# Causal zeros on the exponentials instead of a mask product: a GpSimd affine select in the first attention, with changes to the routing and to the second attention's entry

### Which function is being tuned?

```python
h = _L0_tok_ref(x, ...)                       # 8 sequences of 512 tokens, 192 channels
h = h + _L0_attn_ref(_layernorm(h), ...)
h = h + _L0_ffn_ref(_layernorm(h), ...)       # top 2 of 8 experts
h = h + _L1_attn_ref(_layernorm(h), ...)
h = h + _L1_ffn_ref(_layernorm(h), ...)       # top 2 of 8 experts
# inside _L0_attn_ref, q and k after the rotary embedding:
att = jnp.einsum('bhqd,bhkd->bhqk', q, k) * (1.0 / math.sqrt(D))
att = jnp.where(causal[None, None], att, -jnp.inf)
att = jax.nn.softmax(att, axis=-1)
y = jnp.einsum('bhqk,bhkd->bhqd', att, v)
```

### Which lines change?

In the first attention the identity product is gone, with its tile `behind`. GpSimd sets the exponentials of keys behind the query to zero by `affine_select`, eight calls for each quad, each on the diagonal blocks of two heads (128 partitions x 256 elements), in place. `weigh_values`, and all that comes behind it, stands two steps later and waits for these calls. The norm stands eight steps earlier, and that of the first sequence is done by VectorE. In the second attention two barriers and the memsets between them move into the engines' programs, the first sequence's norm goes to VectorE, and the entry's norm, scale and residual are joined into two fused operations for each tile. In the dispatch the marked token numbers go from GpSimd to ScalarE, the counts of eight tiles become one product in place of eight, and the second layer's logits are made with the router's weights as the stationary side and then turned.

```diff
-        book(b + 25, "G", Q)
+        book(b + 27, "G", Q)
...
-    first, last = -66, SEQ_STEPS * (BATCH - 1) + 82
+    first, last = -74, SEQ_STEPS * (BATCH - 1) + 84
...
+                def hide_later_keys(Q, heads, j):
+                    pool.wait_ge(s["exp_done"], STEPS * Q + T * heads.stop)
+                    at = Q % 2 * QH * HEAD
+                    blocks = probs[:, at:at + QH * HEAD].rearrange("p (i c) -> p i c", i=QH)[
+                        :, heads.start:heads.stop, SEG[j]:SEG[j] + P]
+                    nc.gpsimd.affine_select(blocks, blocks, [[0, len(heads)], [1, P]], ALU.is_ge, 0.0, base=0,
+                                            channel_multiplier=-1).then_inc(s["masked"], 1)
...
+                    if (Q := quad_at(n, 17)) is not None:
+                        for j in range(2):
+                            hide_later_keys(Q, range(2, QH), j)
                     if (Q := quad_at(n, -46)) is not None:
                         rotate(Q)
                     if (Q := quad_at(n, -45)) is not None:
                         low_part(Q)
-                    if (q := seq_at(n, -66)) is not None:
-                        normalize(q)
+                    for j in range(T):
+                        if (Q := quad_at(n, 9 + j)) is not None:
+                            hide_later_keys(Q, range(0, 2), j)
+                    if (Q := quad_at(n, 20)) is not None:
+                        for j in range(2, T):
+                            hide_later_keys(Q, range(2, QH), j)
+                    if (q := seq_at(n, -74)) is not None:
+                        root(q)
+                        if q:
+                            normalize(q)
...
                                      qs[0:ROW + 1, Q % SLOTS, place_of(i), j * P:SEQ], start=True,
-                                     stop=False)
-                    nc.tensor.matmul(cols_ps[:, n % 2, j * P:(j + 1) * P], const["ident_r"][:, :], behind[:, :],
-                                     start=False, stop=True).then_inc(s["turned_in_psum"], 1)
+                                     stop=True).then_inc(s["turned_in_psum"], 1)
...
                     pe.wait_ge(s["exp_done"], STEPS * (Q + 1))
+                    pe.wait_ge(s["masked"], 2 * T * (Q + 1))
...
-                    if (Q := quad_at(n, 20)) is not None:
+                    if (Q := quad_at(n, 22)) is not None:
                         weigh_values(Q)
... (second attention)
-        nc.all_engine_barrier()
-        for at in (0, HALF):
-            nc.vector.memset(minus[at:at + 1, :].bitcast(F32), -1.0)
-        nc.all_engine_barrier()
...
+                        nc.vector.scalar_tensor_tensor(rows, rows, mv3[:, t, 0:1], w["gamma"][:, :],
+                                                       ALU.subtract, ALU.mult).then_inc(s["centred3"], 1)
...
+                        nc.vector.scalar_tensor_tensor(rows, rows, rstd3[:, t:t + 1], z[:, t, :],
+                                                       ALU.mult, ALU.add).then_inc(s["hid_done"], 1)
... (dispatch)
-                    nc.gpsimd.tensor_tensor(
-                        numbered_mark[:, c % 2, :, :], tile_mark[:, c % 2, :, :],
-                        const["token"][:, g * G:(g + 1) * G].unsqueeze(2).broadcast_to([P, G, COLS]),
-                        ALU.mult).then_inc(s["tile_marked"], 1)
...
+                    for i in range(G):
+                        at = g * G + i
+                        ins = nc.scalar.activation(numbered_mark[:, c % 2, i, :], tile_mark[:, c % 2, i, :], ACT.Copy,
+                                                   scale=const["token"][:, at:at + 1])
+                    ins.then_inc(s["tile_marked"], 1)
...
+                            ins = nc.tensor.transpose(lg, lT[:, q % 2, tok], const["ident"][0:E, 0:E])
...
+                    nc.tensor.matmul(ps_c[:, own.start * E:own.stop * E], before[:, :],
+                                     both[:, own, :].rearrange("p t e -> p (t e)"), start=False, stop=False)
                     for t in range(r * G, (r + 1) * G):
-                        nc.tensor.matmul(ps_c[:, t * E:(t + 1) * E], before[:, :], both[:, t, :], start=False, stop=False)
```

More of the change, by code:

```diff
@@ L92, in first_attention @@
             book(b - 42 + 2 * t, "V", (q, t))
[L93 to L96, removed]
+        book(b + 61, "Y", (q, 0))
+        book(b + 62, "Y", (q, 1))
+        book(b + 65, "O", (q, 0))
+        book(b + 67, "O", (q, 1))
     BANKS = 3
@@ L208, in low_weights, with first_norm @@
                                             ALU.subtract).then_inc(s["qkv_lo"], 1)
+                def first_norm():
+                    dve.wait_ge(s["rstd_done"], 2)
+                    for t in range(T):
+                        for to, channels in ((0, slice(0, DIM)), (DIM, slice(CA, DIM))):
+                            width = channels.stop - channels.start
+                            nc.vector.tensor_scalar(xn[:, t, to:to + width], hid[:, t, channels],
+                                                    mv[:, t, 0:1], rstd[:, t:t + 1], ALU.subtract, ALU.mult
+                                                    ).then_inc(s["norm_done"], 1)
                 def prepare():
@@ L215, in prepare @@
                     nc.vector.memset(y[:, :, DIM:2 * P], 0.0).then_inc(s["prepared"], 1)
[L216 to L219, removed]
+                    dve.wait_ge(s["prepared"], 3)
                     nc.vector.memset(y[:, :, DIM:DIM + 1], 1.0).then_inc(s["prepared"], 1)
-                    nc.vector.tensor_scalar(behind[:, :], behind[:, :].bitcast(F32), -MASKED, None, ALU.mult
-                                            ).then_inc(s["prepared"], 1)
-                    dve.wait_ge(s["prepared"], 7)
+                    dve.wait_ge(s["prepared"], 4)
                 def moments(q):
@@ L316, in _ @@
                         row_max(n + AHEAD)
-                    if (q := seq_at(n, -74)) is not None and q:
+                    if (q := seq_at(n, -82)) is not None and q:
                         scale_rows(q)
@@ L330, in _ @@
                         low_weights()
+                        first_norm()
                         prepare()
                     for half in range(2):
-                        if (q := seq_at(n, 66 + half)) is not None:
+                        if (q := seq_at(n, 68 + half)) is not None:
                             leave_stats(q, range(2 * half, 2 * half + 2))
-                    if (q := seq_at(n, 68)) is not None:
+                    if (q := seq_at(n, 70)) is not None:
                         leave_moments(q)
-                    if seq_at(n, 74) == BATCH - 1:
+                    if seq_at(n, 76) == BATCH - 1:
                         leave_last(BATCH - 1)
@@ L342, in _, with root @@
             def _(pool):
-                def normalize(q):
+                def root(q):
                     pool.wait_ge(s["moments_done"], T * (q + 1))
@@ L351, in normalize @@
                                             ).then_inc(s["rstd_done"], 1)
+                def normalize(q):
                     pool.wait_ge(s["rstd_done"], 2 * q + 2)
-                    if q:
-                        wait_filled(pool, ("X", (q - 1, 0)))
-                        wait_filled(pool, ("X", (q - 1, 1)))
+                    wait_filled(pool, ("X", (q - 1, 0)))
+                    wait_filled(pool, ("X", (q - 1, 1)))
                     for t in range(T):
@@ L423, in _ @@
                             copy_ones(q)
-                    if (q := seq_at(n, 69)) is not None:
+                    if (q := seq_at(n, 71)) is not None:
                         leave_root(q)
                     for t in range(T):
-                        if (q := seq_at(n, 74 + t)) is not None and q < BATCH - 1:
+                        if (q := seq_at(n, 76 + t)) is not None and q < BATCH - 1:
                             leave_norm(q, range(t, t + 1))
@@ L508, in _ @@
                         keep_maxima(Q)
-                    if (Q := quad_at(n, 21)) is not None:
+                    if (Q := quad_at(n, 23)) is not None:
                         copy_group(Q)
@@ L563, in _ @@
                         place_stacks(Q)
-                    if (q := seq_at(n, 66)) is not None:
+                    if (q := seq_at(n, 68)) is not None:
                         keep_rows(q)
-                    if (q := seq_at(n, 80)) is not None:
+                    if (q := seq_at(n, 82)) is not None:
                         send_rows(q)
@@ L672, in _ @@
                         pe.wait_ge(s["qkv_lo"], 4)
-                        pe.wait_ge(s["prepared"], 7)
+                        pe.wait_ge(s["prepared"], 4)
                         pe.wait_ge(s["ones_set"], 2)
@@ L798, in partial_moments @@
                 def partial_moments(q, ts):
-                    dve.wait_ge(s["hid_done"], q + 1)
+                    dve.wait_ge(s["hid_done"], T * q + ts.stop)
                     for t in ts:
@@ L883, in entry_norm, with entry_finish @@
```

(95 more changed lines are left out.)

18 lines of the change are left out of this document (6 added, 12 removed).

### What did one profiled run look like?

One profiled execution on the slowest core, in us unless ns is written; L12 is line 12 of the kernel. 1 busy time (PEld: TensorE's weight loads), 2 busy tenths in 40 slices (PEclk: granted clock), 3 DMA queues, 4 the chain that ended last, 5 costly groups with the idle time before them and its releaser, 6 DMA issues. The chain is left out here.

```text
span 2111.0 us, 32147 instructions
## 1 busy us (share of the span) xinstructions
PE 1857.6 (88%) x10326; PEld 1307.8 (62%) x10326; DVE 1308.3 (62%) x3141; ACT 773.2 (37%) x1496; POOL 1046.7 (50%) x820
## 2 busy tenths in 40 slices
PE   3888888897778954999999999999996879999997
PEld 2666666674666743455555565555555767777776
DVE  3655555661568644788888989888763454444443
ACT  3344444454124322544444444454531012222221
POOL 5444444311153425867767686766551144444443
PEclk9899999998679986999999999999997579999999
DMA  3222222223222321000001000000003212222222
GB/s 92 54 57 62 64 61 69 61 54 118 42 65 73 91 65 38 9 20 13 27 12 31 22 25 22 18 9 9 9 16 157 84 23 37 39 38 37 37 39 25
DMA packets 80770, 96.27 MB, mean 46 GB/s; under 512 B 21117, under 2 KB 65570, under 8 KB 79587
## 3 DMA queue, kind: packets, MB, share of 16 engines
q1 hardware_dynamic: 58196, 63.35, 10.5%
q0 software_dynamic: 21648, 30.69, 7.5%
q10 hardware_dynamic: 768, 0.20, 0.0%
HBM read 48.05 MB, written 26.87 MB: 35 GB/s over the span
## 5 line engine op out<-in xcount | busy, mean ns | idle before, releaser
L244 DVE CUSTOM_DVE_ANT_0 a_junk<-a_scores,attn0.causal_wide 128x128 f32<-128x128 f32 (+3 forms) x384 | 180.7, 487 | 177.0 <-PE a_scores L634 176.1
L1007 POOL TENSOR_TENSOR c_sums<-c_sums,c_probs 128x1024 f32<-128x1024 f32 x96 | 229.7, 2392 | 120.8 <-ACT c_probs L1084 118.6
L1084 ACT ACTIVATE c_probs<-c_turned 128x1024 f32<-128x1024 f32 x192 | 197.0, 1026 | 227.5 <-PE c_turned L1243 227.5
L815 DVE TENSOR_REDUCE c_nmax<-c_scores 128x2 f32<-128x1024 f32 x192 | 230.7, 1201 | 63.4 <-PE c_scores L1229 61.6
L438 ACT ACTIVATE a_probs<-a_turned 128x512 f32<-128x512 f32 (+3 forms) x384 | 162.8, 441 | 206.7 <-PE a_turned L648 200.5
L1634 POOL DMA_INDIRECT out<-ffn_y,ffn_order x71 | 112.9, 1590 | 194.5 <-ACT ffn_y L1741 188.4
L1625 POOL DMA_INDIRECT ffn_x<-ffn_src,ffn_order x142 | 137.3, 967 | 121.4 <-DVE ffn_weight L1691 86.0
L841 DVE RECIPROCAL c_den<-c_den 128x128 f32<-128x128 f32 x192 | 179.3, 938 | 14.4 <-ACT c_den L1122 14.2
L1267 PE MATMUL c_y_ps<-c_probs,c_v 128*64 128x512 f32 x768 | 184.1, 600 | 0.2 <-ACT c_y L1124 0.2
L1670 DVE COPY ffn_mxTa<-ffn_mxT_ps 128x128 f32<-128x128 f32 x142 | 41.2, 290 | 212.6 <-PE ffn_mxT_ps L1762 212.6
L634 PE MATMUL a_scores<-a_k_stack,a_q_stack 97*128 97x128 f32 (+3 forms) x384 | 149.4, 395 | 14.7 <-DVE a_nmax L244 8.0
(11 more groups left out here) (291 smaller groups left out, 4396.1 us busy)
## 6 DMA issues: line engine op xcount, KB each, us to landing
ffn_y<-ffn_y SPq DMA_DIRECT2D x71, 96.0 KB
a_k_stack<-a_hi SPq DMA_DIRECT2D x48, 128.0 KB
a_q_stack<-a_hi SPq DMA_DIRECT2D x96, 64.0 KB
ffn_src<-hid SPq DMA_DIRECT2D x16, 384.0 KB, 3.2
ffn1.up<-in_L_up SPq DMA_DIRECT2D x1, 4608.0 KB, 28.4
a_k_stack<-a_lo SPq DMA_DIRECT2D x24, 128.0 KB
a_q_stack<-a_lo SPq DMA_DIRECT2D x48, 64.0 KB
ffn_acc<-hid SPq DMA_DIRECT2D x8, 384.0 KB, 2.6
```

Source lines behind the costliest of these rows:

```text
L244: nc.vector.tensor_tensor_reduce(junk[:, m % 2, 0:(q + 1) * P], rows_ps[:, m % 2, 0:(q + 1) * P], w["causal_wide"][:, (T - 1 - q) * P:T * ...
L815: nc.vector.tensor_reduce(nmax[:, u % 2, t:t + T + 1:T], rows_ps[:, :, :], AX, ALU.max).then_inc(s["max_done"], 1)
L1007: nc.gpsimd.tensor_tensor(total, before, probs[:, u % 2, j, :, :], ALU.add).then_inc(s["summed"], 1)
L1084: nc.scalar.activation(probs[:, u % 2, j, :, :], cols_ps[:, :, :], ACT.Exp, scale=D1 ** -0.5).then_inc(s["exp_done"], 1)
```

### How fast was the old version?

| what | before |
|---|---|
| median of 3 runs | 2114.12 us (2112.88 to 2119.43) |
| the profiled execution: its time, its span | 2113.23 us, 2111.0 us |
| busy over the span: PE, DVE, ACT, POOL | 1857.6, 1308.3, 773.2, 1046.7 us |
| mean granted TensorE clock, share of full speed | 0.929 |
| stretch 100 to 560 us (460 us): PE, DVE, ACT, POOL busy | 400.12, 243.39, 205.59, 154.82 us |
| stretch 1000 to 1500 us (500 us, second attention): PE, POOL busy | 490.94, 352.82 us |
| stretch 1620 to 1670 us (50 us, second dispatch): PE busy | 50.00 us |

### What happened to the run time?

Change in run time: -0.57%.

The changed kernel takes 2106.66 us (median of 7 runs, 2101.89 to 2107.80) beside 2118.53 us for the kernel before (7 runs): a ratio of 0.9943 with an interval of 0.9921 to 0.9965. It is faster by 0.6%, where 89 us or 4% had been forecast.

A forecast was written before the change was run, and what follows sets the result against it. TensorE sets the first attention's pace, but the selects make GpSimd the bound or close to it; 64 us gained there plus 25 us elsewhere make 89 us, giving 2025 us, range 1970 to 2085 us.

The forecast's parts named there:

- 64 from the first attention: First attention: of up to 129 us removed from TensorE, GpSimd's added load leaves a gain of about 8 x 8 us.
- the bound of GpSimd: First attention: 192 selects, 236 us, raise GpSimd to some 49 us a sequence, making it the bound or close.
- an estimate of 1.2 us: First attention: time of one 256-element affine select on GpSimd, taken from the slope of the norm's operations.
- Each mask product takes 242 ns from the engine that sets the pace, 93 us in all: First attention: removing the mask product from each of 384 steps saves TensorE 93 us.
- The earlier norm removes a wait of 5.2 us seven times, 36 us: First attention: TensorE's wait for the norm, once in each sequence, goes seven times, saving 36 us.
- Elsewhere 25 us: Outside the first attention: dispatch marking 12 us, merged counts some 8, second attention's entry without barriers about 5.
- The marking: Dispatch: on ScalarE a chunk takes about 2 us, not 2.76; 8 chunks in two layers give 12 us.
- the merged counts: Dispatch: counts of eight tiles joined into one product give some 8 us.
- Slower if a select costs 2.5 us: First attention: GpSimd needs about 80 us a sequence, some 190 us longer, total about 2280 us; chance of slower 0.10.

The follow-up runs named there:

- the first four runs: From the changed kernel: first attention undone, neither selects nor products, products beside selects, last selects before the rotary sum; 2068.10, 2056.45, 2098.79, 2068.14 us.

### Why was the prediction right on the side and wrong on the size?

The forecast was 2025 us, 89 us less: 64 from the first attention, 25 from the rest. Measured were 12 us less, on the side forecast. The main cause is that the first attention became longer: with the first attention of before put back and all else changed, the kernel takes 2068.10 us, so the new one costs 38.6 us. That cost comes from where two GpSimd instructions stand. With the last two selects of each quad moved ahead of the rotary sum, and nothing else touched, the kernel takes 2068.14 us, not 2106.66: 38.5 us less. The traces show how: TensorE stood still for 1.3 us before a quad's value products, because these selects came behind a sum, a cast on ScalarE and a subtraction, and then did the 32 products in 3.98 us, mostly at 1.2 GHz, where they had taken 2.36 us at 2.4 GHz. With the two selects moved, the waits before the value products from 100 to 480 us, 23.4 us, are gone, and the value products fill 80 us in all, not 100; TensorE's wait for exponentials grew from 35.8 to 47.7 us in return. The clock hardly recovered: TensorE was at 1.2 GHz for 113 of the 400 us from 100 to 500 us with the late selects and for 106 with the early ones.

**The step that failed: the bound of GpSimd was reckoned as a load.** The prediction multiplied 192 selects by an estimate of 1.2 us and found GpSimd nearly full. A select takes 0.41 us, and GpSimd is busy 199 of 400 us. It held TensorE up by its order, not by its load. The prediction had no term for that: it asked how long the selects take, and not which two are the last that the value products wait for, nor what stands before them. (The sum had a slip too: 56 us for a sequence and 49 us of GpSimd make a gain of 7 us, 56 us in all, where the prediction wrote 8 and 64.)

**"Each mask product takes 242 ns from the engine that sets the pace, 93 us in all": mis-sized.** Most of the row's length lies under the next product. In 182 of the 384 steps of the kernel before, about 0.06 to 0.07 us pass from the start of a mask product to the start of the next product; the median is 0.11 us, and the 71 longest distances hold a pause of TensorE. That makes an estimate of 384 x 0.06 = 23 us to 384 x 0.11 = 42 us. The Trainium skill, in "TensorE: Matmul & The Clock Gate", section "Back-to-back issue gap", gives about 56 ns for an isolated product of 128 columns at the full clock and about 81 ns in a stream where weight loads come between; the closest starts of this trace, with a weight load for each product, lie between the two. Even the 23 us were not to be had. In three pairs of runs that differ in the products alone, the kernel without them took 8 us more, 6.5 us more and 3 us less. TensorE's clock was lower without them in each (mean 0.86, 0.87 and 0.87 without, 0.91, 0.95 and 0.94 with), and in all of these six kernels TensorE waited 33 to 52 us for ScalarE's exponentials from 100 to 480 us, against 2.7 us in the kernel before. Which of the two made the products free is not shown. Taking them out was worth nothing that these runs can tell.

**"The earlier norm removes a wait of 5.2 us seven times, 36 us": right in kind, about a third in size.** The wait is gone. With products in place of the selects, so with the earlier norm and the values two steps on, the kernel took 2049.93 us, beside 2068.10 us with the old first attention: 18 us. Of these, 6.7 us lie ahead of the first exponential (it starts at 68.2 us, not 74.9), where VectorE now does the first sequence's norm; the prediction did not count that. The stretch from there to the last value product, which held the seven waits, became 12.6 us shorter. Behind the old wait stood another: TensorE then waited 38.9 us for ScalarE's exponentials.

**"Elsewhere 25 us": right in kind, too small.** It measured 47 us, in the traces 8 in the first dispatch, 8 from there to the second attention's first scores, 7 in the second attention, 24 in the second dispatch. The marking gave less than the forecast of 12 us (2.5 us for a chunk, not 2.0; 16 chunks make some 4.5 us). The second dispatch gave more than the prediction had: it priced the merged counts at 8 us and the turned router product not at all. The two need far fewer weight loads, as the last section shows; no run takes them apart.

**"Slower if a select costs 2.5 us"** didn't come about; the way to lose time was another.

Put together in the order of the runs, in medians: 2115.46 us for the kernel before beside the first four runs; 47.4 less from the other stages, 18.2 less from norm and step order, 21.1 more for selects even when early (GpSimd's rotary sum comes later: ScalarE's wait for it grows from 25.5 to 40.7 us from 100 to 480 us, and TensorE's for the exponentials from 38.9 to 51.8), 2.9 less without products, 38.5 more for the two late selects, which comes to 2106.66 us. The parts depend on the order in which they are taken. That a better place for the selects would also remove the 21 us wasn't tried.

### What carries over to other kernels?

When work moves to an engine with time to spare, don't stop at its load: write down its instructions in order around the last one that somebody waits for, and what each of them waits for in turn. Price a TensorE product that is taken out by the distance to the next start, not by its row's length, and ask what the granted clock will do with the gap.

### What was not expected of the hardware?

- One more 128-column product in each step went with a clock that stayed up longer. Between two kernels that differ in it alone, neither with selects, TensorE's time at 1.2 GHz from 100 to 500 us was 106 us without and 38 us with it, at PE busy 348 and 343 us; in the two other such pairs it was 113 and 72 us, 106 and 51 us. The first pair has pauses of 3 to 4 us at most for ScalarE. The Trainium skill, "TensorE: Matmul & The Clock Gate", section "HAM oscillation — how this bites in real kernels", tells of a loop that waits for DMA between its bursts of products and pays the slow clock in every round. The changed kernel is like it, with 23 falls in 400 us, about one for each quad, but its waits are for GpSimd and ScalarE.
- A stretch can be drawn busy throughout and still run mostly at 1.2 GHz. In the second dispatch of before, TensorE's products fill 50.00 of 50 us in the profile, with weight loads in 47.60 of them, at a granted clock of 0.53. After the change the same part takes some 30 us, with weight loads in 12.94 of them, at 0.96. First before, then after:

```profile
1620.00:1670.00 50.00, 50.00 (x223) 47.60 (x221) 9.85 (x103) 7.91 (x16) 0.00 (x0) 0.53 0.53 227
```

```profile
1638.00:1668.00 30.00, 29.17 (x145) 12.94 (x143) 10.03 (x106) 12.39 (x23) 0.00 (x0) 0.96 0.87 375
```

The router's part of it is 128 products of 8 columns, drawn 35.1 us long, which became 32 of 512 columns, 16.9 us, and 32 small turns, 3.3 us. First before, then after:

```profile
L1526 PE MATMUL ffn_logits_ps<-ffn1.router_b,ffn_xTb 64*128 64x8 f32 x64 | 18.1, 355 | 0.0
L1525 PE MATMUL ffn_logits_ps<-ffn1.router_a,ffn_xTa 128*128 128x8 f32 x64 | 17.0, 339 | 0.0
```

```profile
L1542 PE MATMUL ffn_gate<-ffn_xTa,ffn1.router_a 128*8 128x512 f32 x16 | 8.7, 626 | 0.0
L1543 PE MATMUL ffn_gate<-ffn_xTb,ffn1.router_b 64*8 64x512 f32 x16 | 8.2, 591 | 0.0
L1560 PE MATMUL ffn_logits_ps<-ident,ffn_lT 8*128 8x8 f32 x32 | 3.3, 207 | 0.3 <-ACT ffn_lT L1493 0.3
```

- An affine select of 256 elements a partition took 407 ns on GpSimd, less than half of a two-operation tensor-scalar on 192 elements (1005 ns after the change).
